# Rows of whole numbers turned by a transposing DMA instead of by TensorE, in the full rounds and the second phase

### What is the reference?

```python
def _L0_ffn_ref(lhs, rhs):                       # the int8 product
    lhs_scale = _absmax_scale(lhs, (2,))         # max|row| / 127
    rhs_scale = _absmax_scale(rhs, (0,))
    q_lhs = jnp.clip(jnp.round(lhs / lhs_scale), -127, 127).astype(jnp.int8)
    q_rhs = jnp.clip(jnp.round(rhs / rhs_scale), -127, 127).astype(jnp.int8)
    acc = jax.lax.dot_general(q_lhs, q_rhs, ...)
    return acc.astype(jnp.float32) * lhs_scale * rhs_scale

x = x + 0.5 * _L0_ffn_ref(_layernorm(x), L0_ffn_rhs)
x = x + _L0_attn_ref(_layernorm(x), Wq, Wk, Wv, Wgk1, Wgk2, bgk2, Wg, gnw, Wo)   # gated linear attention, 16 heads
x = x + 0.5 * _L0_ffn_ref(_layernorm(x), L0_ffn_rhs)
```

### What was edited?

In the full rounds but the last, and in the second phase, the eight transposes and the copy are replaced by one `dma_start_transpose` from `T1` to the half `i` of `UQT`. For the rounds' tiles SyncE issues it, in its queue ahead of the spill and the loads; a store of the rounds (`o_store` of tile 1) moves behind the first turn of the round after. In the second phase ScalarE issues it. The product waits for the transfer's semaphore `d_uq`, and so does VectorE ahead of the next writing of `T1`. The rounds ahead (and the turn for the first full round) stay as they were. The wait for `a_ms` that stood in the turn moves to `pe_a`.

```diff
     def pe_uq(e, n, il):
         e.wait_ge(*at("v_t1", n, il))
-        if n > NP + 1:
-            e.wait_ge(*at("a_ms", n - 2, 1, 1))
...
     def pe_f1(e, n, il):
-        e.wait_ge(*at("a_uq", n, il))
+        e.wait_ge(*(at("a_uq", n, il) if n <= NP else (d_uq[il], 16 * (n - NP))))
...
     def pe_a(e, r, il):
-            if r + 1 == NR:
+            if r > NP:
                 e.wait_ge(*at("a_ms", r - 1, 1, 1))
...
-    def pe_uqb(e, t):
-        e.wait_ge(*at("v_t1b", t))
-        for dt in range(8):
-            ins = e.transpose(bank(4 + t % 2).bitcast(BF16)[:, dt * 128:(dt + 1) * 128],
-                              T1[:, dt * 128:(dt + 1) * 128], IDB[:, :])
-        done(ins, "t_uqb", t)
-
     def pe_f2(e, t):
-        e.wait_ge(*at("a_uqb", t))
+        e.wait_ge(d_uq[t % 2], 16 * (NM + t // 2))
...
-            if more:
-                pe_uq(e, r + 1, 0)
             pe_qk(e, "q", WQ, r, 0)
-            if more:
-                pe_uq(e, r + 1, 1)
             pe_qk(e, "q", WQ, r, 1)
...
-            if t <= ntm:
-                pe_uqb(e, t - 1)
             if t >= 2:
                 pe_f2(e, t - 2)
...
     def dve_magic(e, n, il):
         if il == 1:
-            e.wait_ge(*at("t_uq", n, 0))
+            e.wait_ge(*(at("t_uq", n, 0) if n <= NP else (d_uq[0], 16 * (n - NP))))
         elif n > 0:
-            e.wait_ge(*at("t_uq", n - 1, 1))
+            e.wait_ge(*(at("t_uq", n - 1, 1) if n - 1 <= NP else (d_uq[1], 16 * (n - 1 - NP))))
...
-        if t > 0:
-            e.wait_ge(*at("t_uqb", t - 1))
+        e.wait_ge(d_uq[(t + 1) % 2], 16 * (NM - 1 + (t + 1) // 2))
         done(e.tensor_scalar(T1[:, :], y[:, :], -ROUND, None, ALU.add), "v_t1b", t)
...
+    def uq_turn(e, i):
+
+        e.dma_start_transpose(UQT[:, i * D:(i + 1) * D].rearrange("p (c x) -> p c x", x=128), T1[:, :]).then_inc(
+            d_uq[i], 16)
+
...
     def act_uqb(e, t):
-        e.wait_ge(*at("t_uqb", t))
-        done(e.copy(UQT[:, (t % 2) * D:(t % 2 + 1) * D], bank(4 + t % 2).bitcast(BF16)), "a_uqb", t)
+        e.wait_ge(*at("v_t1b", t))
+        if t > 1:
+            e.wait_ge(*at("t_f2", t - 2, 1))
+        uq_turn(e, t % 2)
...
         for n in range(NR):
+            for il in range(2):
+                if n > NP:
+                    e.wait_ge(*at("v_t1", n, il))
+                    e.wait_ge(*at("t_f1", n - 1, il, 1))
+                    uq_turn(e, il)
+                if n > NP + 1 and il == 0:
+                    o_store(e, n - 2, 1)
             if is_main(n):
                 for il in range(2):
                     x_spill(e, n, il)
...
             if n > NP:
-                for il in range(2):
-                    o_store(e, n - 1, il)
+                o_store(e, n - 1, 0)
+        o_store(e, NR - 2, 1)
```

More of the change, by code:

```diff
@@ L137, in signal @@
         S[name] = Signal(sem(name), keys)
-    for nm in ("t_uq", "t_u", "v_t1", "v_x2", "v_var2", "v_u", "v_ul", "a_uq", "a_istd2", "a_uh"):
+    for nm in ("t_u", "v_t1", "v_x2", "v_var2", "v_u", "v_ul", "a_istd2", "a_uh"):
         signal(nm, fronts)
+    for nm in ("t_uq", "a_uq"):
+        signal(nm, [(n, il) for n, il in fronts if n <= NP])
     for nm in ("t_tk", "t_s", "v_h", "a_khn"):
@@ L159, in build_program @@
         signal(nm, halves(tiles))
-    for nm in ("v_varb", "a_istdb", "v_t1b", "t_uqb", "a_uqb", "v_y"):
+    for nm in ("v_varb", "a_istdb", "v_t1b", "v_y"):
         signal(nm, tiles)
@@ L180, in build_program @@
     d_gst = [sem(f"d_gst{c}") for c in range(4)]
+    d_uq = [sem("d_uq0"), sem("d_uq1")]
     d_small, d_gwo, d_wo, d_o = sem("d_small"), sem("d_gwo"), sem("d_wo"), sem("d_o")
@@ L1046, in scalar_body @@
             if more:
-                for il in range(2):
-                    act_uq(e, r + 1, il)
+                if not is_main(r):
+                    for il in range(2):
+                        act_uq(e, r + 1, il)
                 act_istd2(e, r + 1, 0)
@@ L1079, in scalar_body @@
         act_rs(e, NR - 1, 1)
+        act_uqb(e, 0)
         act_ofh(e, NR - 1, 1)
[L1081 to L1085, removed]
+        for t in range(1, ntm):
+            act_istdb(e, t)
+            act_uqb(e, t)
     def gpsimd_body(e):
```

### What did one profiled run look like?

One profiled execution on the slowest core, in us unless ns is written; L12 is line 12 of the kernel. 1 busy time (PEld: TensorE's weight loads), 2 busy tenths in 40 slices (PEclk: granted clock), 3 DMA queues, 4 the chain that ended last, 5 costly groups with the idle time before them and its releaser, 6 DMA issues.

```text
span 1187.5 us, 22080 instructions; the slowest of 8 cores (1180.9 to 1187.5 us)
## 1 busy us (share of the span) xinstructions
PE 1112.5 (94%) x8708; PEld 729.4 (61%) x8708; DVE 683.5 (58%) x1095; ACT 350.9 (30%) x588; POOL 153.2 (13%) x158
## 2 busy tenths in 40 slices
PE   4569798999999999999999999999999999999997
PEld 3236354657857857857857857857858744444443
DVE  6686868564374374374374374374342356666666
ACT  1513131331451451451451451441441410001100
POOL 1388876100000000000000000000000000000000
PEclk9689898999999999999999999999999999999999
DMA  8423433111001001001001001000007112332221
GB/s 279 121 75 121 142 124 124 49 43 55 18 36 55 18 37 55 18 36 55 18 37 55 18 37 55 18 36 36 2 36 226 77 36 74 123 121 108 107 89 71
DMA packets 26916, 84.57 MB, mean 71 GB/s; under 512 B 4928, under 2 KB 4928, under 8 KB 26816
## 3 DMA queue, kind: packets, MB, share of 16 engines
q1 hardware_dynamic: 22304, 67.45, 16.4%
q0 software_dynamic: 4224, 14.68, 3.8%
q10 hardware_dynamic: 288, 1.05, 0.4%
HBM read 53.81 MB, written 29.36 MB: 70 GB/s over the span
## 4 chain that ended last, share of the span: by engine, by line
PE 89%; DVE 5%; DVEq 2%; ACT 2%; issue 1%; DMA 1%; ACTq 0%
PE PS L327 19%; PE PS L366 16%; PE PS L487 14%; PE PS L382 14%; PE PS L298 6%; PE PS L503 4%; PE PS L449 2%; PE PS L469 2%; PE PS L350 2%; PE PS L313 2%; PE PS L430 1%; PE PS L457 1%; DMA XS<-x 1%; DVE BC L704 1%; PE PS L289 1%
## 5 line engine op out<-in xcount | busy, mean ns | idle before, releaser
L487 PE MATMUL PS<-WV,WQ 128*128 128x512 bf16 x768 | 170.1, 382 | 2.8 <-ACT R L972 2.8
L327 PE MATMUL PS<-WV,UTH 128*128 128x512 bf16 x704 | 162.8, 385 | 1.3 <-DVE UTL L691 1.1
L487 PEld LDWEIGHTS PS<-WV,WQ 128*128 128x128 bf16 x768 | 75.4, 98 | 94.9 <-issue 5.8
L382 PE MATMUL PS<-UTH,WG 128*128 128x256 bf16 x1024 | 129.0, 273 | 0.0
L327 PEld LDWEIGHTS PS<-WV,UTH 128*128 128x128 bf16 x704 | 68.1, 99 | 87.0 <-issue 13.1
L382 PEld LDWEIGHTS PS<-UTH,WG 128*128 128x128 bf16 x1024 | 98.8, 98 | 17.5 <-issue 4.6
L1151 POOL TENSOR_SCALAR HBD<-HS,PAR 128x256 f32<-128x256 f32 x32 | 17.9, 571 | 699.5 <-PE PS L457 555.4
L366 PE MATMUL PS<-UTH,WK 128*128 128x256 bf16 x704 | 87.5, 273 | 0.0
L327 PE MATMUL PS<-WV,UTL 128*128 128x512 bf16 x352 | 83.2, 379 | 0.0
L298 PE MATMUL PS<-WF,UQT 128*128 128x512 bf16 x320 | 74.0, 385 | 3.4 <-ACT UQT L908 3.4
L366 PEld LDWEIGHTS PS<-UTH,WK 128*128 128x128 bf16 x704 | 68.8, 98 | 11.5
(11 more groups left out here) (170 smaller groups left out, 1766.6 us busy)
## 6 DMA issues: line engine op xcount, KB each, us to landing
XS<-x SPq DMA_DIRECT2D x20, 512.0 KB, 4.0
x2s<-XS SPq DMA_DIRECT2D x16, 512.0 KB, 2.7
os<-OFS SPq DMA_DIRECT2D x16, 512.0 KB, 2.6
WQ<-os SPq DMA_DIRECT2D x16, 512.0 KB, 4.4
WK<-x2s SPq DMA_DIRECT2D x16, 512.0 KB, 3.6
y<-WK SPq DMA_DIRECT2D x16, 512.0 KB, 2.6
WG<-wf SPq DMA_DIRECT2D x8, 512.0 KB, 15.4
WQ<-wv SPq DMA_DIRECT2D x4, 512.0 KB, 20.3
```

The source lines that it names most:

```text
L327: ins = e.matmul(ps, x[:, dt * 256 + il * 128:dt * 256 + (il + 1) * 128], WV[:, c:c + 512], start=(n == 0), stop=(n == 23))
L382: ins = e.matmul(ps[:, m * 256:(m + 1) * 256], WG[:, c:c + 128], x[:, dt * 256:(dt + 1) * 256], start=(n == 0), stop=(n == 23))
L487: ins = e.matmul(ps, OT[t % 4][:, b:b + 128], WV[:, c:c + 512], start=(n == 0), stop=(n == 23))
```

### How long did it take before?

| | us |
|---|---|
| time, median of 3 runs | 1189.71 (1189.23 to 1190.19) |
| the profiled execution's own time / its span | 1189.52 / 1187.5 |
| TensorE busy over the span | 1112.5 (94%) |
| VectorE, ScalarE, GpSimd busy | 683.5, 350.9, 153.2 |
| TensorE busy in the stretch 495 to 580 (one full round) | 84.8 of 85, granted clock 1.00 |
| TensorE busy in 895 to 1187.5 (second phase and the round's end ahead of it) | 281.0 of 292.5 |
| VectorE idle after the second T1 of a round (ends 534.6), until `q` half 0 is done | 3.55 |
| T1 written in the second phase (starts, one tile each) | 1001.63, 1015.54, 1029.81 |
| TensorE's wait for T1 of the last tile | 3.5 |
| DMA x2s<-XS, os<-OFS, XS<-x (512 KB each), issue to landing, median | 2.7, 2.6, 4.0 |

### Did it help?

The kernel now needs 1.0% less time.

The kernel after the change takes 1176.87 us (median of 4 runs, 1175.9 to 1178.16) against 1189.47 us before (4 runs, 1189.08 to 1190.19): a ratio of 0.9897, 95% interval 0.9885 to 0.9909, 12.6 us or 1.0% faster. The profiled execution took 1176.73 us; its slowest core, core 5, has a span of 1174.8 us.

The account below looks back on a forecast made before the run. The prediction took TensorE to bound the full rounds and second phase: 14 x 0.44 + 16 x 0.45 = 13.4 us gained, less 1.5 us at the last tile, from 1189.47 us. It forecast 1178 us, range 1174 to 1192.

Parts of the forecast that it names:

- The bound: Full rounds and second phase: TensorE runs nearly without gaps, 84.8 of every 85 us in rounds; work removed shortens the end.
- The sum: Full rounds and second phase: 14 x 0.44 + 16 x 0.45 = 13.4 us gained, less 1.5 us; 1178 us.
- the second phase's term: Second phase: 16 turns removed from TensorE, each worth 0.45 us from one start to the next.
- The transfer's time: Rounds and second phase: a turn by DMA lands in 4 to 8 us; in the second phase up to about 13 is free.
- The case that was to make the kernel slower: Turn takes 16 us: second phase loses 39 us, rounds 43 us over seven, near 1270 us; slower overall had chance 0.20.
- The last tile: End of second phase: both earlier products done while T1 is made, last waits for whole transfer; some 3 us worse at 8.
- The 1.5 us that it took off for this place: Last tile, without slack: 1.5 us taken off the gain because the last product waits for the whole transfer.

### Why was the prediction right?

**The bound.** The prediction said that TensorE bounds the rounds and the second phase, so that its turns come straight off the end. That is the main cause, and it is shown: 26 of the 30 turns lie in two stretches of TensorE that became 5.3 and 6.2 us shorter, 11.5 of the 12.6 us gained. With the transfers in place and TensorE's transposes put back beside them, unread, the kernel took 1188.1 to 1190.5 us, the time of the kernel before (1189.5), against 1176.9 without them. ScalarE's copies, which stayed away in that run, gave nothing that shows. The stretch from the first to the last attention product of the rounds is 632.4 us long wherever TensorE turns and 627.1 where the DMA does, in every kernel and core within 0.1 us: 5.3 us for the 12 turns in it, 0.44 each, what one start to the next had shown.

**The sum.** The prediction counted 14 turns of the rounds and 16 of the second phase, 13.4 us, less 1.5 at the end, and gave 1178 us; measured were 1176.9. The two parts do add up: with the DMA in the rounds only the kernel took 1182.4 and 1183.4 us, in the second phase only 1181.1 to 1184.8. But the second phase's term was counted two turns too high. Only 14 of its 16 stand ahead of the last Wo product; what follows hangs on VectorE's last T1, which is begun 6.7 us after that product with or without the turns. On the slowest cores of the two profiled executions (core 6 before, core 5 after; spans 1187.5 and 1174.8) the 12.7 us are made up so:

| stretch on TensorE | before | after | gain |
|---|---|---|---|
| to the first attention product (2 turns in it) | 299.4 | 297.1 | 2.3 |
| to the last attention product (12 turns) | 632.4 | 627.1 | 5.3 |
| to the first Wo product | 10.7 | 10.6 | 0.1 |
| to the last Wo product (14 turns) | 223.0 | 216.8 | 6.2 |
| to the last int8 product | 16.5 | 17.6 | -1.1 |
| to the end | 5.5 | 5.6 | -0.1 |

Two turns explain 0.9 of the 2.3 us in the first stretch. The other 1.4 stay open: that stretch scattered from 293.6 to 300.0 us over the cores before and from 289.8 to 297.2 after, and it holds the setup, which the change does not touch. Averaged over eight cores it was 295.3 to 296.7 us in the three kernels where TensorE turns in the rounds and 294.2 and 294.6 in two where the DMA does. So the sum came out near the time partly by luck: a gain of the start stood in for what the last two turns did not give.

**The transfer's time.** The prediction expected 4 to 8 us and held that up to about 13 us cost nothing. The transfer took 3.1 us from issue to landing, less than expected, and no wait of TensorE from 300 us on names a transfer. The Trainium skill, "VectorE: DVE Perf Modes", section "The three transpose paths", gives 1309 ns for one 128x128 block by DMA, and the prediction's estimate from it was 10.5 us for eight. The trace disagrees with that estimate: eight blocks in one transfer landed after 3.1 us. No run here turns a lone block. The case that was to make the kernel slower, a turn of 16 us, was far off; its price, near 1270 us, was also some 6 us too high by its own rows, since its 43 us in the rounds are counted against a round that already lacks the turns.

**The last tile.** The prediction's step here failed: it said that both earlier products would be done while the last T1 is made, and that the last product would wait for its transfer. Instead product 14 (of 0 to 15) waited 4.75 us for VectorE, because both kernels write every tile's product into the same two PSUM banks, and VectorE reads product 13 only after it has made the last T1. The same held before the change: there too product 14 starts 1.69 us after VectorE starts on the last T1, and the last turn ran within that time. So the turns of the last two tiles had cost nothing, and taking them away gave nothing. The last transfer was issued at 1159.3 us and landed 3.1 us later, while product 14 was still running (VectorE read the second half of it at 1166.3 us). With two pairs of banks in turn, product 14 ran at once and the last product then waited 3.72 us for the DMA, as the prediction had it.

The 1.5 us that it took off for this place were near the 1.1 measured, but that was luck: no product waited for the transfer. What was lost is granted clock behind the pause. The views by stretch of the two kernels show it (stretch in us, its length, busy time of TensorE, its weight load, VectorE, ScalarE and GpSimd with counts, granted clock, DMA share, GB/s): the pause, and the 5 us from TensorE's next matmul. After:

```profile
1155.43:1160.18 4.75, 0.00 (x1) 0.03 (x1) 4.07 (x9) 0.34 (x2) 0.00 (x0) 0.79 0.00 0
1160.18:1165.18 5.00, 5.00 (x13) 1.82 (x14) 2.43 (x3) 0.00 (x0) 0.00 (x0) 0.52 0.54 157
```

Before:

```profile
1169.80:1173.25 3.45, 0.00 (x1) 0.04 (x2) 2.78 (x7) 0.85 (x1) 0.00 (x0) 0.99 0.00 0
1173.25:1178.25 5.00, 5.00 (x22) 2.39 (x23) 3.27 (x4) 1.01 (x1) 0.00 (x0) 0.67 0.26 105
```

After the change TensorE paused 4.75 us and then had a clock of 0.52, close to the lower of its two levels (0.50, 1.2 of 2.4 GHz), over 5 us; before, it paused 3.45 us, turned the last tile and went on, and the clock was 0.67 over as long a stretch. That the longer pause is the reason is not shown. With the DMA in the full rounds only, so that TensorE again turned the last tile after a pause of 3.45 us, core 7 ran its next 5 us at 0.50:

```profile
1165.92:1170.92 5.00, 5.00 (x18) 2.25 (x19) 3.04 (x4) 1.01 (x1) 0.00 (x0) 0.50 0.26 105
```

From the last Wo start to the last int8 matmul all 16 cores of the two traces with the DMA in the second phase and one pair of banks (the kernel after, and the one with the DMA in the second phase only) took 17.4 to 18.0 us. Of the 24 cores of the three traces in which TensorE turns there, 19 took 16.2 to 16.7 us and five 17.7 to 17.8. The loss came on every core after the change, and on some cores without it.

### What carries over to other kernels?

Where one engine runs without gaps, work moved off it is worth its time from one start to the next, not its busy time (0.44 us a turn here, shown as 0.61), and only as many times as it stands ahead of the last wait for another engine; count from there, not over the whole kernel. A move to the DMA is free when the time from the data's writing to its reader, and to the buffer's next writing, is longer than the landing: here 9 us or more against 3.1. Ahead of the end, look at who frees the PSUM banks as well as at who brings the data.

### What did the runs show of the hardware?

- One transposing DMA of 128x1024 bf16 between SBUF buffers took 1.22 us of its queue's time to issue, where a plain one of 512 KB took about 0.33, and landed 3.1 us after the issue (at most 4.4); plain stores of as many bytes (woh<-OFS, wol<-OFS) landed after 2.7 and 3.1. The Trainium skill, "Advanced Engine Details and Errata", section "X-Bar Transpose (TRN2)", says that transposing DMAs are as fast as regular ones; the landing times agree with that, the issue times do not.
- It makes 1056 packets under 512 bytes: the pages count 4928 such packets before the change and 36608 after it, with 30 transfers; with 14 transfers they count 19712 and with 16 21824, which gives the same.
- TensorE's granted clock can drop after a short pause, and not always. At the start of the second phase every profiled TensorE paused for 2.8 to 3.0 us; behind it core 6 of the kernel before ran at 0.72 for 6 us and core 2 of the same execution at 1.00; their stretches between the Wo products are 223.0 and 221.1 us. After the change core 5 ran at 0.72 there and core 2 at 1.00, with 216.8 and 215.1 us. Over all cores that stretch has two lengths, 221.1 to 221.4 or 222.7 to 223.1 us with TensorE's turns, and 214.8 to 215.1 or 216.5 to 216.8 with the DMA's: some 1.7 us of scatter that comes with and without the change.
